# A two-layer GraphSAGE kernel: other order of the head, x products made early for three strips instead of four

## The diff under test

`HOIST` goes from 4 to 3, so strip 3 transposes its x and multiplies it in its own stage. In the head's order, the counting of the later panes (`C 1`) goes behind the first transposes and one product, and the scale steps `M`, `S`, `D` and the high parts move against the other pieces. With six pieces fewer in the list, the 25 windows are spread over 18 pieces instead of 24, and the branch `J` still stands after the 13th. VectorE makes two maxima before it reads the second count, makes two hot batches earlier against the test, and in `finish_first` alternates hot batches with low parts; `take_slots(1)` comes after the fourth low part instead of the second.

```diff
@@ -53,7 +53,7 @@
     MIDDLE = N // 2
     FAR = 1 << 15
     SPRAY = T // 15 * 15
-    HOIST = 4
+    HOIST = 3
     XPIECES = [(0, 4), (4, 9), (9, 17), (17, ST)]
     XFIRST = 2
     XC = 5
@@ -353,7 +353,7 @@
 
         def first_plan():
 
-            plan = [("C", 0), ("C", 1), ("T", 0), ("T", 1), ("X", (0, 0)), ("X", (0, 1)), ("U", (0, 0)), ("U", (0, 1)),
+            plan = [("C", 0), ("T", 0), ("T", 1), ("X", (0, 0)), ("X", (0, 1)), ("U", (0, 0)), ("C", 1), ("U", (0, 1)),
                     ("R", 0), ("U", (0, 2)), ("U", (0, 3)), ("W", 0), ("W", 1), ("G", 0)]
             made = 2
             rest = []
@@ -362,8 +362,8 @@
                 if s == 1:
                     rest += [("T", 2), ("T", 3)]
             rest += [("T", k) for k in range(4, WBANKS)]
-            after = {5: [("M", 0)], 7: [("P", 0)], 9: [("D", 0), ("S", 0)], 10: [("O", 0)], 12: [("J", 0), ("S", 1)],
-                     14: [("S", 2)], 16: [("S", 3)], 18: [("S", 4)], len(rest) - 1: [("R", 1)]}
+            after = {6: [("M", 0)], 7: [("P", 0)], 8: [("S", 0)], 9: [("D", 0)], 10: [("O", 0), ("S", 1)],
+                     12: [("J", 0), ("S", 2)], 14: [("S", 3)], 16: [("S", 4)], len(rest) - 1: [("R", 1)]}
             for i, piece in enumerate(rest):
                 plan.append(piece)
                 plan += after.get(i, [])
@@ -847,9 +847,9 @@
             then(V.tensor_tensor(disorder, dst_i, dst_next, ALU.is_gt))
             then(V.tensor_reduce(odd, disorder, AX.X, ALU.add))
             find_edges(0, 1, near_in[0], 1)
-            find_rows(1, NG, 2)
             max_piece(0)
             max_piece(1)
+            find_rows(1, NG, 2)
             dve.wait_ge(tables_ready, 3)
             join_rows(0)
             take_slots(0)
@@ -865,26 +865,26 @@
             find_scale(0)
             hot_batch(0, 6)
             take_scale(0)
+            hot_batch(0, 7)
             dve.wait_ge(ends_summed, 1)
             then(V.tensor_tensor(pane_edges[0:GS, :], bank[DEG][0:GS, AT_END:AT_END + NG], first_edge[0:GS, 0:NG],
                                  ALU.subtract))
             then(V.tensor_scalar(pane_over[0:GS, :], pane_edges[0:GS, :], float(CAP), None, ALU.is_gt))
             then(V.tensor_reduce(pane_most[0:GS, :], pane_over[0:GS, :], AX.X, ALU.max))
             V.tensor_tensor(odd[0:GS, :], odd[0:GS, :], pane_most[0:GS, :], ALU.add).then_inc(odd_ready, 1)
-            hot_batch(0, 7)
+            hot_batch(0, 8)
             dve.wait_ge(odd_summed, 1)
             V.tensor_copy(flag, bank[DEG][0:1, AT_ODD:AT_ODD + 1]).then_inc(flag_ready, 1)
 
             def finish_first():
-                hot_batch(0, 8)
                 join_rows(1)
-                for i in range(9, batches_in(0)):
-                    hot_batch(0, i)
                 for c in range(NSPLIT):
+                    if 9 + c < batches_in(0):
+                        hot_batch(0, 9 + c)
+                    if c == 4:
+                        take_slots(1)
                     dve.wait_ge(high_ready, c + 1)
                     low_part(x_in[0:T, c * XC:(c + 1) * XC, :], c * XC, XC, 0)
-                    if c == 1:
-                        take_slots(1)
                 take_degree(1)
 
             dve.wait_ge(flag_ready, 1)
```

## The computation

```python
def sage_conv(x, edge_index, Wl, bl, Wr):
    src, dst = (edge_index[0], edge_index[1])
    msg = x[src]
    agg = jax.ops.segment_sum(msg, dst, num_segments=N_NODES)
    cnt = jax.ops.segment_sum(jnp.ones((edge_index.shape[1],), x.dtype), dst, num_segments=N_NODES)
    agg = agg / jnp.maximum(cnt, 1.0)[:, None]
    return agg @ Wl.T + bl + x @ Wr.T
h = sage_conv(x, edge_index, W1l, b1l, W1r)      # 256 -> 512
h = jax.nn.relu(h)
out = sage_conv(h, edge_index, W2l, b2l, W2r)    # 512 -> 256
x = _layernorm(x + out, axis=-1)
```

## Where the time went without the edit

| what | value |
|---|---|
| time, median of 3 | 575.7 us |
| the profiled execution's own time | 573.21 us |
| its span in the profile | 571.3 us |
| mean granted TensorE clock | 0.979 |
| PE busy | 517.7 us (91%) |
| DVE busy | 238.2 us (42%) |
| ACT busy | 170.2 us (30%) |
| POOL busy | 43.4 us (8%) |

### Profiler output for the unedited kernel

How to read it: one execution, slowest core, us unless ns; L and a number is a source line. 1 busy time by engine, 2 the same in 40 slices (tenths; PEclk the granted TensorE clock), 3 DMA queues, 4 the chain that set the end, 5 groups by cost and what they waited for, 6 DMA issues and landing times. The chain is left out here.

```text
span 571.3 us, 6690 instructions
## 1 busy us (share of the span) xinstructions
PE 517.7 (91%) x2606; PEld 287.9 (50%) x2606; DVE 238.2 (42%) x541; ACT 170.2 (30%) x319; POOL 43.4 (8%) x40
## 2 busy tenths in 40 slices
PE   2867879999999899999998999999979999999995
PEld 2534445444444454454444544544646566666663
DVE  4672377453655455464444424100132155233232
ACT  1444653243233234322432343211131122111111
POOL 5510103000300020030000100010000000000000
PEclk9997799999999999999999999999989999999998
DMA  6761044005430300130021001200427933212111
GB/s 149 132 154 37 16 175 204 2 18 179 144 147 27 82 8 0 39 79 0 10 64 36 0 1 48 61 10 10 112 60 163 419 79 90 59 45 55 45 46 36
DMA packets 28170, 43.44 MB, mean 76 GB/s; under 512 B 3240, under 2 KB 26645, under 8 KB 27367
## 3 DMA queue, kind: packets, MB, share of 16 engines
q1 hardware_dynamic: 26183, 41.53, 24.9%
q0 software_dynamic: 896, 0.90, 0.7%
q10 hardware_dynamic: 1056, 0.53, 0.3%
HBM read 24.85 MB, written 18.10 MB: 75 GB/s over the span
## 5 line engine op out<-in xcount | busy, mean ns | idle before, releaser
L1137 PE MATMUL bank<-counts 128*128 128x500 f32 (+2 forms) x426 | 192.1, 584 | 8.2 <-DVE counts L762 4.8
L740 DVE TENSOR_TENSOR work<-work 128x1024 f16<-128x1024 f16 (+4 forms) x164 | 110.5, 721 | 111.2 <-PE bank L1137 111.2
L1137 PE MATMUL bank<-counts,parts 125*128 125x500 f16 (+1 forms) x700 | 144.9, 351 | 5.5 <-ACT counts L1031 3.6
L1137 PE MATMUL bank<-parts,counts 125*125 125x512 f16 x625 | 137.8, 384 | 2.7 <-DVE parts L747 2.7
L1031 ACT CAST counts<-bank 128x500 f16<-128x500 f32 (+1 forms) x157 | 90.0, 577 | 118.6 <-PE bank L1137 118.5
L1137 PEld LDWEIGHTS bank<-parts,counts 125*125 125x125 f16 x625 | 86.0, 138 | 54.1 <-issue 3.2
L1137 PEld LDWEIGHTS bank<-counts 128*128 128x128 f32 (+1 forms) x426 | 73.2, 192 | 67.7 <-issue 56.8
L1137 PEld LDWEIGHTS bank<-counts,parts 125*128 125x128 f16 x700 | 61.2, 97 | 58.8 <-ACT counts L1031 4.3
L1137 PEld LDWEIGHTS bank<-work 128*128 128x128 f16 x625 | 48.9, 100 | 58.6 <-issue 44.7
L1137 PE MATMUL bank<-work 128*128 128x125 f16 x625 | 62.4, 223 | 2.5 <-issue 2.4
L962 DVE SCALAR_TENSOR_TENSOR work<-bank,udegree,work 125x256 f32<-125x256 f32 x25 | 12.1, 483 | 76.7 <-PE bank L1137 57.1
(11 more groups left out here) (104 smaller groups left out, 213.6 us busy)
## 6 DMA issues: line engine op xcount, KB each, us to landing
counts_strips<-counts SPq DMA_DIRECT2D x2, 3125.0 KB, 13.6
counts<-counts_strips SPq DMA_DIRECT2D x1, 6250.0 KB, 22.2
z_rows<-counts SPq DMA_DIRECT2D x25, 120.0 KB
work<-z_rows SPq DMA_DIRECT2D x5, 600.0 KB
work<-residual_rows SPq DMA_DIRECT2D x25, 120.0 KB
out_dram<-work SPq DMA_DIRECT2D x25, 120.0 KB
xs<-in_x SPq DMA_DIRECT2D x6, 480.0 KB
residual_rows<-xs SPq DMA_DIRECT2D x6, 480.0 KB
```

Of the source, the lines that this page charges most:

```text
L740: return V.tensor_tensor(hot[:, at % 2, 0:pairs, :, 0:r], each, mine, ALU.is_equal)
L1137: return M.matmul(o, a, b, start=start, stop=stop)
```

## Timing with the edit

Faster: a run takes 1.3% less time than it did.

The kernel after takes 567.29 us (median of 4 runs, 566.25 to 569.98) against 575.02 us before in the same session (4 runs, 574.27 to 577.16). The ratio is 0.9867 with a 95% interval of 0.9822 to 0.9911. Its profiled execution took 566.25 us, with a span of 564.4 us.

What follows compares the result with a forecast made beforehand. The prediction took VectorE's chain behind the branch to limit the head: aggregation 15.5 us sooner, less 7.7 us paid back in strip 3, gains 7.8 us. It forecast 568.3 us, range 564.5 to 572.5.

Steps and rivals of the forecast that it cites:

- The start of the aggregation: End of the head: first aggregation product at about 65.5 us instead of 81.24, 15.5 us sooner.
- The two waits: TensorE's head waits before C 1 (2.72 us, to be filled) and before M (3.65 us, about 2 us off).
- the pieces behind the first of them: Head, pieces behind the wait ahead of C 1: to start about 2.5 us earlier, as transposes fill it.
- What strip 3 pays back: Strip 3's own stage: x products again about 9 us at full clock, less a 1.18 us wait, so 7.7 us.
- The clock: the step that failed: Head: with less idle time the granted clock may hold, worth up to 4 us more.
- the sum: Whole kernel: 15.5 us sooner in the head less 7.7 us paid back in strip 3, 7.8 us gained.
- VectorE's chain of hot batches, low parts and slots: Head behind the branch: five low parts, four hot batches, slots and joins, about 14 us from near 51 us, the limit.

## Looking back

### Why the prediction was right

**The outcome and its main cause.** The forecast was 568.3 us, in a range of 564.5 to 572.5; it took 567.29 us, down from 575.02, ratio 0.9867 (0.9822 to 0.9911). The head before the first aggregation is 15.45 us shorter (aggregation starts at 65.79 us instead of 81.24), and strip 3's x products, which stood in it, come back in their own stage for 8.52 us. In the head TensorE is busy for 8.40 us less (56.51 us before, 48.11 after), since these products are gone from it, and idle for 7.05 us less, at nearly the same mean clock (0.92 and 0.90). Of the 15.45 us, 9.91 lie behind the branch, where the products had stood (23.52 us before, 13.61 after), and 5.54 ahead of it: TensorE passes it at 52.18 us instead of 57.72. With the products moved and the old order kept, the part behind the branch was also 10.1 us shorter, and the kernel took 567.27 us. So the products cost about as much in their new place as they did in the head, and the gain, 6.9 us in the profiled spans, is about the idle time that went.

**The start of the aggregation.** "About 65.5 us, 15.5 us sooner" was forecast, and it was 65.79 us and 15.45. The two waits went nearly as said: the one for VectorE's comparisons (2.72 us) vanished, that ahead of the maxima went from 3.65 to 1.97 us, where about 2 us less was forecast. But the pieces behind the first of them were to start 2.5 us earlier, and the turn of the gathered rows came 1.62 us earlier (20.62 us instead of 22.24). The branch was to come near 51 us, and TensorE passed it at 52.18.

**What strip 3 pays back.** The forecast had 7.7 us: the products again at 9 us, less one wait of 1.18 us. At a full clock it is less, 6.86 us (strip 3 took 59.99 us with the products moved and the old order kept, against 53.13 before). The wait of 1.18 us went as forecast, but the wait for gathered rows in the same stage grew from 1.06 to 1.90 us, so that only 0.34 us of waiting were saved, and the rest of the stage grew by 7.2 us and not by 9. In the kernel after it was 8.52 us, because the granted clock fell in that stage.

**The clock: the step that failed.** The prediction said that the clock may hold in the head, for up to 4 us. It didn't hold: it was 0.54 from 37.5 to 45 us and 0.55 from 57.5 to 65 us, which can have cost as much as the low clock in the head before (6.6 us at most, against 6.5). And it fell in places that the sum did not have at all, strips 3 and 4, for about 1.65 us each. Over the span, the granted clock was 0.975 after against 0.979 before. In both strips TensorE waits 1.90 us for gathered rows, and right behind the wait twelve products take 4.19 or 3.98 us instead of 2.69. With twelve idle transposes in each of these waits, both strips ran at 1.00 and took 59.99 and 59.85 us instead of 61.65 and 61.50, and the kernel took 563.31 us (ratio 0.9813, 0.9773 to 0.9852). That fits the wait as the cause, but doesn't prove it: with the products moved and the old order kept, the same two stages ran at 1.00 with their waits unfilled. Over all traces, the clock fell behind six of twelve unfilled waits of 1.90 us and behind none of 26 waits of 1.05 or 1.06 us. What decides between the two outcomes stays open.

**Why the parts don't add.** The new order with strip 3's products left in the head took 566.88 us (ratio 0.9867), the old order with the products moved 567.27 us (0.9849), and both together 0.9867. One thing that overlaps is the clock. Its mean is 0.982 to 0.985 in the timed runs with the products moved alone, 0.970 to 0.982 with the order alone, and 0.970 to 0.981 with both. Taking from the span of each timed run what its low clock can have cost at most, the medians are 561.6 us before, 556.1 with the products moved, 553.5 with the order and 550.2 with both. These are gains of 5.5, 8.0 and 11.4 us, where the spans as they stand give 8.6, 9.0 and 8.6: the overlap shrinks from 9 us to about 2. It is an estimate, since the low clock costs nothing while TensorE waits, and since both changes together were timed in another session, in which the kernel before was 0.8 us faster. One trace each, by the same count, gives 2.1, 5.2 and 9.0 us, so it takes more than one.

The other thing that overlaps is the pace of the windows. In all three kernels 16 of the 25 windows stand ahead of the branch, instead of 13 before, and they fill waits: from the turn of the maxima to the branch, leaving out the gap at the branch itself, the traces show TensorE waiting 2.75 us before, 0.49 us with the products moved, and not at all in the other two. No run has the pace alone, so how the gain divides between the pace, the rest of the order and the products moved isn't shown.

**What limits the head now.** The prediction named VectorE's chain of hot batches, low parts and slots behind the branch, about 14 us from a branch near 51 us. VectorE starts again behind the branch at 48.66 us and is done with the slots at 65.22 us. In between it works for about 12.7 us, with four low parts and not five, as the fifth runs after the slots, and waits 3.85 us for TensorE. In the same trace TensorE waits behind the branch 4.42 us for windows that ScalarE stores, and 0.25 us for VectorE's slots. ScalarE starts again at 54.89 us, 3.04 us after its last copy. The Trainium skill says under "Runtime: NRT & Kernel Launch", in the section "Instruction fetch mechanics", that a taken branch whose target isn't near breaks the sequential prefetch and waits for a fetch; the gap of 3.04 us without a releaser at the branch agrees with it, though no run here shows a fetch. The gap isn't new, as it was 3.30 us before, and with two high parts taken ahead of the branch it was 1.17 us. In that run the part behind the branch shrank by 2.1 us, at a clock of 1.00, with nearly the same waits in sum (4.42 us instead of 4.67), and VectorE's wait came last, with 1.43 us; but the branch came 3.0 us later. So which engine sets the end of the head isn't settled. That the forecast of 65.5 us came within 0.3 us of the measured start is in part luck: the branch came later than assumed, VectorE had less to do than assumed, and it waited in between.

### What to carry to other kernels

Work moved off a crowded stretch into a stage that TensorE fills costs its full time there, less any wait that it covers: here it cost 6.9 us at a full clock and 8.5 us as measured, for 8.4 us less work in the head. What is won is the idle time that goes. Price both sides at the same clock, then ask which waits of TensorE the move leaves or shifts, because a wait of under 2 us can be followed by several us of products at half rate. When two halves of a change each bring the whole gain, look at the granted clock, and at what both halves have in common, here the pace of the windows. Where an otherwise unavoidable wait stands between dense products, a few idle transposes in it may be worth trying, but count the falls over several executions, as one trace at full clock proves little.

### What was not expected of the hardware

The same wait costs clock in one execution and not in another. Strip 4 of the kernel before has the very wait of 1.90 us that strip 4 of the kernel after has, and its products keep their rate. So it was with six of the twelve unfilled waits of this length in all traces. The timeline of TensorE before, then after:

```profile
304.56 0.30 PE L1191 MATMUL bank<-ident,work 100*128 100x100 f32 x1 [1.90 <-DVE work L689]
...
305.87 2.70 PE L1137 MATMUL bank<-counts,parts 125*128 125x500 f16 x12
```

```profile
296.27 0.30 PE L1191 MATMUL bank<-ident,work 100*128 100x100 f32 x1 [1.90 <-DVE work L689]
...
297.96 3.98 PE L1137 MATMUL bank<-counts,parts 125*128 125x500 f16 x12
```

The Trainium skill, "TensorE: Matmul & The Clock Gate", section "What's actually happening", says that the gate watches activity in windows that run free of the kernel, so that the same kernel changes rate at other points from run to run. The two traces agree with it, as the same wait ends at 304.56 us in one and at 296.27 us in the other, though no run here shows the windows.

The first products change their rate at other points as well, though the profile's PEclk stands at 1.00 there. In the kernel after, four products at 13.13 us take 3.70 us, and the next four, at 18.86 us, 1.92. The kernel with the wait ahead of the maxima filled has the same instructions up to there, and in its profiled execution they went at half rate for longer:

```profile
13.10 3.70 PE L1137 MATMUL bank<-counts 128*128 128x500 f32 x4 [0.67 <-ACT counts L1017]
...
20.22 3.68 PE L1137 MATMUL bank<-counts 128*128 128x500 f32 x4
23.69 0.37 PE L1191 MATMUL bank<-ident,work 100*128 100x100 f32 x1
```

The turn of the gathered rows came at 23.69 us there and at 20.62 us in the kernel after: 3.1 us from the same instructions. So a difference of 2 or 3 us in one trace's head is no evidence by itself.
